# Two graph layers over one dense adjacency: the two-group closing turn moved from second to third place

**Trace summary.** The page is one execution under the profiler, slowest core; times in us unless marked ns, Lnnn a source line. Parts: engine busy times, 40 slices in busy tenths (PEclk is TensorE's granted clock), DMA queues, the critical chain, the costliest instruction groups (busy, mean ns, idle before and its releaser), DMA issues.

```text
span 972.4 us, 10862 instructions
## 1 busy us (share of the span) xinstructions
PE 926.4 (95%) x4768; PEld 421.4 (43%) x4768; DVE 185.2 (19%) x401; ACT 72.6 (7%) x169; POOL 28.8 (3%) x74
## 2 busy tenths in 40 slices
PE   4689999999999999999999999999999999998992
PEld 1123333434456665444444444444444444443441
DVE  1010022212211211111100111011011010054666
ACT  2101200000000000000000000000000000013332
POOL 1000000000000000000000000000000000000000
PEclk9899999999999999999999999999999999998996
DMA  9999999999999999999999899899899878899900
GB/s 364 420 422 421 421 421 421 421 421 412 420 421 392 380 391 375 408 370 350 405 371 412 339 377 361 310 423 354 310 417 404 308 255 308 274 411 394 399 25 22
DMA packets 50516, 353.18 MB, mean 363 GB/s; under 512 B 6180, under 2 KB 6180, under 8 KB 8228
## 3 DMA queue, kind: packets, MB, share of 16 engines
q1 hardware_dynamic: 48672, 350.25, 90.3%
q10 hardware_dynamic: 1796, 2.23, 0.6%
HBM read 350.36 MB, written 2.10 MB: 362 GB/s over the span
## 4 chain that ended last, share of the span: by engine, by line
PE 85%; DMA 9%; DVE 3%; SPq 1%; ACT 1%; issue 1%; ACTq 0%; DVEq 0%
PE psum L680 37%; PE psum L691 22%; PE psum L733 17%; DMA adj_slots<-in_adj 7%; PE psum L747 3%; PE psum L749 2%; DMA adj_slots<-in_u 2%; PE psum L796 1%; PE psum L813 1%; PE psum L705 1%; SPq L296 1%; PE psum L782 1%; SPq L285 0%; DVE feats L582 0%; DVE stat L585 0%
## 5 line engine op out<-in xcount | busy, mean ns | idle before, releaser
L680 PE MATMUL psum<-adj_slots,feats 128*64 128x512 f32 x1896 | 612.1, 600 | 23.8 <-DMA adj_slots<-in_adj 13.9
L733 PE MATMUL psum<-adj_slots,feats 128*64 128x512 f32 x808 | 354.0, 592 | 0.0
L680 PEld LDWEIGHTS psum<-adj_slots,feats 128*64 128x64 f32 x1896 | 213.7, 138 | 252.0 <-issue 196.5
L691 PE MATMUL psum<-adj_slots,feats 128*64 128x512 f32 x1088 | 259.5, 596 | 0.4 <-DVE feats L500 0.4
L691 PEld LDWEIGHTS psum<-adj_slots,feats 128*64 128x64 f32 x1088 | 106.7, 138 | 126.6 <-issue 117.0
L733 PEld LDWEIGHTS psum<-adj_slots,feats 128*64 128x64 f32 x808 | 110.0, 137 | 84.3 <-issue 79.4
L516 DVE TENSOR_TENSOR agg<-psum,agg 128x512 f32<-128x512 f32 (+1 forms) x49 | 33.8, 690 | 365.7 <-PE psum L691 268.6
L747 PE MATMUL psum<-adj_slots,feats 128*64 128x512 f32 x152 | 68.6, 594 | 1.7 <-DMA adj_slots<-in_adj 1.6
L749 PE MATMUL psum<-adj_slots,feats 128*64 128x512 f32 x152 | 68.7, 594 | 0.0
L317 POOL TENSOR_TENSOR adj_slots<-adj_slots,ident 128x128 f32<-128x128 f32 x64 | 27.1, 454 | 813.9 <-PE psum L680 813.9
L491 DVE TENSOR_TENSOR norm_scratch<-psum,feats 128x256 f32<-128x256 f32 x16 | 6.8, 425 | 215.6 <-PE psum L705 215.6
(11 more groups left out here) (61 smaller groups left out, 213.6 us busy)
## 6 DMA issues: line engine op xcount, KB each, us to landing
adj_slots<-in_adj SPq DMA_DIRECT2D x330, 1024.0 KB, 9.8
adj_slots<-in_x SPq DMA_DIRECT2D x4, 512.0 KB, 14.6
adj_slots<-in_u SPq DMA_DIRECT2D x4, 512.0 KB, 15.3
out<-agg ACTq DMA_DIRECT2D x8, 256.0 KB, 3.9
w_par<-in_w ACTq DMA_DIRECT2D x4, 16.0 KB, 9.1
w_lead<-in_w ACTq DMA_DIRECT2D x4, 16.0 KB, 9.9
w_par<-in_b ACTq DMA_DIRECT2D x2, 0.2 KB
```

The source lines that it names most:

```text
L680: yield nc.tensor.matmul(UP[k % 2][h * D:(h + 1) * D, :], feats[:, v.j * TPB + t, 0:D], blk[:, t, :], start=not seen[h], stop=not todo[h])
L691: yield nc.tensor.matmul(bank[h * D:(h + 1) * D, :], feats[:, v.j * TPB + t, D:2 * D], blk[:, t, :], start=not seen[h], stop=last and t == ...
L733: done = nc.tensor.matmul(LOW[k % 2], feats[:, v.j * TPB + t, D:2 * D], adj_slots[:, v.slot, t, :], start=not lows, stop=lows == lows_todo ...
```

**Old kernel.**

| | before |
|---|---|
| median of 3 runs | 973.2 us |
| the profiled execution's own time | 974.23 us |
| its span | 972.4 us |
| mean granted TensorE clock | 0.982 |
| TensorE matmul busy | 926.4 us (95%) |
| VectorE busy | 185.2 us (19%) |
| ScalarE busy | 72.6 us (7%) |
| chain that ended last: line 680, 691, 733 | 37%, 22%, 17% |
| DMA, mean over the span | 363 GB/s |

**Computes.**

```python
# x, u: (8192, 64); adj: (8192, 8192); W: (128, 64); b: (64,); all fp32
x = layernorm(x + adj @ (x * (u >= 0.1) / 0.9))
deg = clip(sum(adj, axis=1) + 1, 1)
z = concat([x, (adj @ x + x) / deg]) @ W + b
r = relu(z)
out = layernorm(x + r / max(norm(r), 1e-12))
```

**Change tried.** The list of pairs becomes 6, 5, 7, 4, 3, 2, 1, 0 where it was 6, 7, 5, 4, 3, 2, 1, 0. The blocks of the closing turns are used, and those not kept in SBUF are loaded, in that order.

```diff
--- before.py
+++ after.py
@@ -118,7 +118,7 @@
 
 def closing_order():
 
-    return [NB // 2 - 2, NB // 2 - 1] + list(range(NB // 2 - 3, -1, -1))
+    return [NB // 2 - 2, NB // 2 - 3, NB // 2 - 1] + list(range(NB // 2 - 4, -1, -1))
 
 
 def blocks_of(k, ev):
```

**Predicted.** The prediction took TensorE's path to the end to bound the kernel, with its fourth-turn stall set by VectorE's order: 973.2 + 4.2 = 977.4 us, 8 times in 10 between 975.6 and 979.6 us.

**Effect.** About level: a run takes 0.49% more time than it did.

With the short turn third the kernel takes 977.36 us (median of 4 runs, 976.34 to 978.46); the kernel before, run beside it, takes 972.81 us. The ratio is 1.0049, with a 95% interval of 1.0031 to 1.0066. The span of the profiled execution went from 972.4 to 976.5 us.

A forecast was written before the change was run, and what follows sets the result against it.

The forecast's parts named there:

- The delay of the first normalising: VectorE's second closing turn: line 614 starts near 870.5 and line 574 near 872.0, 4.2 us later.
- nothing behind it had slack: First result's finish, ScalarE's copy and rectifier, second normalising and line 614 follow one another, so none takes up the 4.2 us.
- TensorE gets to the same wait at the same time as before: TensorE's wait in the fourth turn: reached at an unchanged time, since the same eight groups lie ahead of it.
- The stall: TensorE's wait in the fourth turn for VectorE to close the third turn's columns: grows from 3.0 to about 7.2 us, once.
- The matmuls behind the stall: TensorE's slow matmuls after the fourth turn's wait: taken to cost the same as before.
- The way to the other side: After TensorE's longer wait, matmuls run at full speed, 3.1 us come back: about 974.3 us; no separate chance given.
- Transfers: Loads near the change: do not set TensorE's stall, as they stop near slice 38 of 40, ahead of their use.

**Why the prediction was right.**

The forecast was 977.4 us, and 977.36 us was measured. The main cause of the loss is the order of VectorE's work in the second closing turn: it closes the columns of that turn before it normalises the result of the first, and with a turn of three groups of matmuls in second place, where one of two groups stood, the columns are complete only after a third group. Normalising began at 872.28 us in place of 867.78 us. What follows it on VectorE and ScalarE came as much later, and at its end TensorE's stall in the fourth turn, in front of the product that spreads the third turn's degrees (the degree product, line 796), was 6.90 us in place of 2.97 us. With VectorE's second turn alone rearranged to normalise first, and the new order of turns kept, the kernel took 973.38 us, the old time within the measurement (1.0007, 0.9997 to 1.0017). With the old order kept and normalising alone held back by 3.7 us, it took 976.71 us. With the old order kept and VectorE rearranged to normalise first, it took 973.58 us, so the rearrangement is no gain of its own.

The mechanism was right; that the two figures meet within 0.04 us is luck. Of the four executions two took about 976.3 us and two about 978.4 us, and none the median between them; what parts the two pairs was not looked into. The loss beside the kernel before is 4.55 us, with an interval of 3.0 to 6.4 us, and the parts below are off by a few tenths each, partly against one another.

- The delay of the first normalising was forecast as 4.2 us, from one product with the weights (0.93 us) and one group (3.4 us) more in front of the closing of the second turn's columns (line 614). In the trace line 614 moved by 4.67 us. Of that 0.30 us had come about before the closing turns began, so the change itself made 4.37 us of it, and 0.93 + 3.43 = 4.36 us is the work that came in between. The normalising, which had waited 0.2 us for ScalarE before, moved by 4.50 us.
- That nothing behind it had slack was right. ScalarE's rectifier of the second result, the second normalising and the closing of the third turn's columns all moved by 4.5 us, each still bound to the one before. In the kernel before VectorE was busy for 57% of the closing turns (73.1 of 127.3 us) and ScalarE for 30%; what counts is that their work of these turns is one chain, and that TensorE waits for its end.
- That TensorE gets to the same wait at the same time as before was nearly right. It came 0.58 us later: 0.30 us of the difference lies before the closing turns, and most of the other 0.28 us is a wait for VectorE's scaling of the second turn's own rows (line 632), which came late too and which the forecast does not name. That wait adds nothing to the time, since it comes off the stall: the stall's end is VectorE's to set.
- The stall was forecast at about 7.2 us and was 6.90 us, against 2.97 us before; with the 0.28 us that TensorE lost between the first closing turn and the stall it is 7.18 us.
- The matmuls behind the stall were taken to cost the same. They took 0.45 us less, 6.85 against 7.30 us for the degree product and the sixteen matmuls behind it. Together 0.30 + 0.28 + 3.93 - 0.45 = 4.06 us, beside the forecast of 4.2 us and a span that grew by 4.1 us; without the 0.30 us from before the closing turns it is 3.76 us.
- The way to the other side, that after a longer wait the matmuls run at full speed and bring back 3.1 us, did not happen; 0.45 us came back. (From start to start the loss before was 3.0 us and not 3.1: the degree product took 1.77 us, and the 1.98 us in its row overlaps the next.) TensorE's granted clock by stretches (columns: stretch in us from the span's start, its length, busy time and count of PE, of weight loads, of VectorE, ScalarE and GpSimd, granted clock, DMA share, GB/s), first of the kernel before, then of the changed one, each in front of the stall, in it, at the degree product, in the sixteen matmuls and after them:

```profile
880.60:884.30 3.70, 3.70 (x21) 1.42 (x17) 3.22 (x8) 0.21 (x1) 0.00 (x0) 1.00 1.00 409
884.30:887.26 2.96, 0.00 (x0) 0.00 (x0) 2.83 (x6) 0.63 (x1) 0.00 (x0) 0.86 1.04 438
887.26:889.03 1.77, 1.76 (x5) 0.53 (x7) 1.04 (x3) 0.59 (x3) 0.00 (x0) 0.50 0.98 412
889.03:894.56 5.53, 5.53 (x18) 1.60 (x16) 1.38 (x2) 2.79 (x9) 0.00 (x0) 0.62 1.00 414
894.56:899.00 4.44, 4.44 (x52) 2.13 (x50) 2.17 (x7) 0.81 (x2) 0.00 (x0) 1.00 0.77 285
```

```profile
881.20:884.90 3.70, 3.67 (x21) 1.25 (x16) 0.00 (x0) 3.09 (x10) 0.00 (x0) 1.00 1.02 423
884.90:891.77 6.87, 0.00 (x0) 0.00 (x1) 6.22 (x14) 0.84 (x2) 0.00 (x0) 0.87 1.02 425
891.77:893.53 1.76, 1.76 (x4) 0.53 (x6) 1.04 (x3) 0.59 (x3) 0.00 (x0) 0.50 1.01 419
893.53:898.62 5.09, 5.09 (x19) 1.51 (x16) 1.38 (x2) 2.80 (x9) 0.00 (x0) 0.67 0.48 193
898.62:903.00 4.38, 4.38 (x52) 2.08 (x50) 2.11 (x7) 0.81 (x2) 0.00 (x0) 1.00 0.67 269
```

In both kernels the clock is 1.00 (2.4 GHz) up to the stall, falls within it (0.86 and 0.87 on the mean), is 0.50 (1.2 GHz) in the degree product, back at 1.00 somewhere within the sixteen matmuls (0.62 and 0.67 on the mean) and 1.00 after them. A stall 2.3 times as long did not cost more matmul time at the low level. The Trainium skill, in "TensorE: Matmul & The Clock Gate", Part 1, says that this clock gate is either at half or at full rate and never between; the stretches of 0.50 and 1.00 agree, and the means between them are those of stretches that hold the change.

Transfers were rightly left out: none of TensorE's waits in these turns that the trace lists is released by a transfer, and the loss went away with the loads in their new order.

**What to carry to other kernels.**

Where the program of one engine does two things in a turn, one that needs the end of this turn and one that needs only the turn before, and the second stands behind the first, their right order hangs on how long the turn is: changing the order of long and short turns changes which of the two is ready first. Before such a move, look for each wait that names the end of a turn and ask what stands behind it in that engine's program. A chain across two engines that are busy for 57% and 30% of the time can be the path, and where nothing on it has slack a delay at its head arrives whole at its end; here 4.5 us at the head was 4.5 us at the line that releases TensorE.

**What the runs showed of the hardware.**

How much a stall of TensorE costs afterwards did not follow its length. Behind a wait of 2.92 us (normalising held back, old order) the 32 small matmuls took 0.95 us and the granted clock stayed at 1.00; behind 2.97 us (the kernel before) the degree product took 1.77 us at a clock of 0.50; behind 3.28 us (new order, normalising first) it took 0.91 us, and only the sixteen matmuls after it were slow, 5.13 us in place of 3.4; behind 3.29 us (old order, normalising first) it took 1.77 us and the sixteen 5.34 us; behind 3.46 us (normalising held back) 1.76 and 4.23 us; behind 6.90 us (the changed kernel) 1.76 and 5.09 us. Two stretches of the run with the new order and normalising first show its degree product at full clock and the matmuls behind it at 0.67 on the mean:

```profile
888.02:888.93 0.91, 0.91 (x4) 0.34 (x6) 0.83 (x2) 0.01 (x1) 0.00 (x0) 1.00 1.04 432
888.93:894.06 5.13, 5.13 (x18) 1.55 (x16) 1.58 (x3) 3.38 (x11) 0.00 (x0) 0.67 1.01 422
```

What decides where the clock falls was not tried. By these stretches it leaves an uncertainty of up to about 3 us (1.77 - 0.91 and 5.5 - 3.4) in a forecast for this kernel that removes or adds one short stall.
